# Four graph layers on one core: tiles numbered by edge count, node work moved into the two convolutions' loops, sums 128 columns apart

## Chip, core and metric

One core of a Trainium2 chip. The metric is the device time of one execution in microseconds (us). PE is TensorE, DVE VectorE, ACT ScalarE, POOL GpSimd, SP SyncE, which here issues DMAs. 0.3% of this kernel's time is about 29 us.

## What is computed

Four layers on a graph of 6,250 nodes with 128 features and 100,000 edges; behind each, `x = layernorm(x + layer(x))`. The change concerns the first layer, two graph convolutions, and the node work next to it:

```python
deg = segment_sum(w2, dst2); dinv = rsqrt(deg); norm = dinv[src2] * w2 * dinv[dst2]
conv(x, W, b) = segment_sum(norm[:, None] * (x @ W)[src], dst) + b
h = relu(conv(x, W1, b1)); h = relu(conv(h, W2, b2)); x = layernorm(x + h @ Wfc + bfc)
```

Layer two (gat) begins with a layernorm with gain and shift, a product with `W_in` and two narrow products for its scores. It, layer three (hgt) and layer four (l3) gather rows by edge too.

## The kernel before, in words

The nodes lie in 49 tiles of 128 (the last one partial), in the order of their numbers, and `x_cur` holds them all in SBUF, tile beside tile. Stages follow one another, each closed by `new_stage()`, a barrier of all engines. First all inputs are loaded and the edges are brought into order: a histogram stage (its DVE chain at L403 to L417) counts the edges of each tile, a sort stage places each edge's record, and a stage in front of the first convolution ("back": products L993, store of the table L931) makes the table `t0 = dinv * (x @ W1)` in HBM. Edges sorted by target fill 832 columns of 128, each column within one tile; a list in SBUF (`d_tile`) tells which.

A convolution (`convolve`, 1643 to 2983 and 3015 to 4351 us) runs through these columns, eight at a time, here called a half; four halves make one turn of its loop, 26 turns, 104 halves. For each half:

- DVE copies weights (L1115), makes eight one-hot matrices (L1123), adds the sums of the half before to the accumulator `acc_gcn` (L787, two adds of 4 tiles each, four columns' window), copies the indices for the gathers three halves on (L718), and makes the operands of a histogram (L1134, L898). That histogram, for the layers by source, is extra work that both convolutions carry along.
- POOL issues eight indirect DMAs (L732), each of 128 rows of the table, into one of four buffers.
- PE clears two windows in PSUM (L775), multiplies each column's one-hot matrix with the gathered rows (L778), and does twenty matmuls for the histogram (L1163, L1165).
- ACT makes the other operands of the histogram (L1093, L1096, L1101) once PE has done those of the half before last.

POOL's gathers of a half wait for its index tile and a free buffer; an add waits for PE's sums; PE's products wait for the landed rows and the one-hot matrices. Every engine's order is the order of its program.

Behind the first convolution a stage (n1: L1185, L1193, store L1206) makes `t1` in groups of seven tiles; behind the second come decode (L1222 to L1253), which unpacks the histogram, and n2, the rest of layer one and the beginning of gat, in seven groups of seven tiles: scaling, transposes, products with W2, Wfc, W_in and w_uv, two layernorms (`Norm`: moments L819, L823, L825 on DVE, a power of -0.5 on POOL L841, scaling L829, L831). Later stages are gat, n3, hgt, n4, l3 and n5; n5 is the last layernorm and the store of the result. The first load of `x` is one DMA of 48 tiles on SP, waited for by the stage's first DVE step (L267) together with all other loads.

## Time and profile before

| | |
|---|---|
| median of three runs | 9587.02 us (9570.67 to 9599.79) |
| profiled execution, its time / span | 9603.7 / 9601.9 us |
| mean granted PE clock | 0.688 |
| busy: PE, DVE, POOL, ACT | 5412.9, 4543.4, 4959.1, 3198.8 us |
| first, second convolution | 1340, 1336 us |
| n1, n2, n5 | 32, 164, 74 us |

Busy times are those of the whole span; engines overlap, so they don't add up to it. A row of a timeline gives start and duration in us, the engine, the line, the instruction with what it writes and reads, and in brackets how long the engine was idle before it and what the profile takes for the cause.

### The profile page before, as it was taken

The numbers are of one execution on the slowest core, as the hardware profiler recorded it, in microseconds if no ns is written. First come the engines' busy times: TensorE is split into PE (matmuls) and PEld (weight loads), VectorE is DVE, ScalarE is ACT, GpSimd is POOL, SyncE is SP. The second block draws the span as 40 slices with busy tenths as digits, with TensorE's granted clock in tenths as the row PEclk, the third lists the DMA queues.
The fourth block names the chain that finished last, engine by engine and source line by source line (L and its number), as shares of the span: only waits on it lengthen the run. The fifth ranks groups of instructions, "written<-read, shape, count | busy, mean of one in ns | idle before, by whom it ended". The sixth has DMA issues, their size and how long they took to land. (4 is left out here: it accounts for less than half of the span.)

```text
span 9601.9 us, 114633 instructions
## 1 busy us (share of the span) xinstructions
PE 5412.9 (56%) x26553; PEld 3895.7 (41%) x26554; DVE 4543.4 (47%) x11882; ACT 3198.8 (33%) x7471; POOL 4959.1 (52%) x4989
## 2 busy tenths in 40 slices
PE   6666665555554555555144344873544556677774
PEld 4444443333333333334133333433444444455553
DVE  7455454444444444446343334433444446555556
ACT  0111111333332333331133323443444443344442
POOL 0555554666665666662555554015555540366664
PEclk6555556677776677776555666996767767788887
DMA  1111111111112111121445445345555562455555
GB/s 44 38 41 41 37 40 45 41 41 42 42 41 48 40 42 41 41 41 35 119 133 143 133 132 126 105 155 152 166 163 161 171 153 62 143 175 177 175 176 133
DMA packets 809342, 920.09 MB, mean 96 GB/s; under 512 B 116834, under 2 KB 646762, under 8 KB 809002
## 3 DMA queue, kind: packets, MB, share of 16 engines
q0 software_dynamic: 198144, 441.54, 18.2%
q1 hardware_dynamic: 394794, 368.51, 12.3%
q10 hardware_dynamic: 216320, 109.07, 3.9%
q8 instruction: 36, 0.59, 0.0%
q14 instruction: 48, 0.39, 0.0%
HBM read 724.85 MB, written 193.87 MB: 96 GB/s over the span
## 5 line engine op out<-in xcount | busy, mean ns | idle before, releaser
L732 POOL DMA_INDIRECT arena<-t,stage_idx x3328 | 3284.4, 987 | 2410.7 <-DVE stage_idx L718 1014.3
L778 PE MATMUL ps<-arena 128*128 128x128 f32 (+2 forms) x8320 | 1839.8, 370 | 597.1 <-issue 517.5
L787 DVE TENSOR_TENSOR arena<-arena,ps 128x512 f32 (+2 forms) x1040 | 834.5, 802 | 2418.5 <-DMA d_rec<-arena 1257.8
L778 PEld LDWEIGHTS ps<-arena 128*128 128x128 f32 x8320 | 1559.1, 250 | 841.1 <-issue 743.5
L775 PE MATMUL ps<-int_tmp 128*128 128x256 bf16 (+2 forms) x2080 | 571.4, 365 | 1161.3 <-issue 615.4
L688 POOL DMA_INDIRECT d_rec<-arena x784 | 769.5, 982 | 765.6 <-DVE arena L591 530.3
L2422 POOL DMA_INDIRECT arena<-t,stage_idx x832 | 828.0, 995 | 445.1 <-issue 222.2
L1163 PE MATMUL ps<-arena 128*128 128x416 f16 x3328 | 847.1, 388 | 367.1 <-issue 365.8
L1622 PE MATMUL ps<-arena 128*128 x2496 | 391.8, 300 | 711.8 <-DVE arena L1848 371.9
L775 PEld LDWEIGHTS ps<-int_tmp 128*128 128x128 bf16 x2080 | 177.8, 111 | 1336.9 <-issue 764.4
L1622 PEld LDWEIGHTS ps<-arena 128*128 128x128 f32 (+1 forms) x2496 | 357.1, 213 | 761.5 <-issue 743.7
L1101 ACT ACTIVATE arena<-arena 128x128 f16<-128x128 f16 x1664 | 662.5, 480 | 6.9
L1093 ACT ACTIVATE arena<-arena 128x24 f32 (+1 forms) x208 | 45.8, 220 | 1723.0 <-remote 1398.0
L1163 PEld LDWEIGHTS ps<-arena 128*128 128x128 f16 x3328 | 318.1, 108 | 676.4 <-issue 553.0
L841 POOL TENSOR_TENSOR small<-small,neg_half 128x7 f32<-128x7 f32 x35 | 58.5, 1673 | 940.7 <-DVEq L826 940.7
L649 PE MATMUL ps<-arena 128*128 128x49 f32 x1568 | 347.3, 407 | 325.4 <-DVE arena L540 294.5
L1527 ACT ACTIVATE arena<-iota_row,stage_lw 128x128 f32<-128x128 f32 x1664 | 508.6, 388 | 6.8
L649 PEld LDWEIGHTS ps<-arena 128*128 128x128 f32 x1568 | 336.0, 325 | 378.9 <-issue 377.2
L1123 DVE TENSOR_SCALAR arena<-iota_row,stage_lw 128x128 f32<-128x128 f32 x1664 | 469.8, 368 | 7.6
L2455 ACT ACTIVATE arena<-iota_row,small 128x128 f32<-128x128 f32 x832 | 254.6, 388 | 600.9 <-DMA s_loT<-arena 465.6
L2473 PE MATMUL ps<-arena 128*128 x1664 | 283.6, 324 | 158.9 <-issue 156.3
L2519 DVE TENSOR_TENSOR arena<-ps,arena 128x512 f32<-128x512 f32 x208 | 143.1, 688 | 453.8 <-DMA arena<-t,stage_idx 307.8
(383 smaller groups left out, 8267.3 us busy)
## 6 DMA issues: line engine op xcount, KB each, us to landing
spill<-arena ACTq DMA_DIRECT2D x208, 512.0 KB
arena<-spill SPq DMA_DIRECT2D x208, 512.0 KB
arena<-t,stage_idx POOLq DMA_INDIRECT x4160
arena<-d_loT SPq DMA_DIRECT2D x208, 256.0 KB
arena<-s_loT SPq DMA_DIRECT2D x104, 512.0 KB
arena<-key_d SPq DMA_DIRECT2D x98, 512.0 KB
t<-arena SPq DMA_DIRECT2D x98, 512.0 KB, 2.9
d_rec<-arena POOLq DMA_INDIRECT x784
```

The costliest lines, as they stand in the source:

```text
L649: last = nc.tensor.matmul(pick_bank(b)[:, i * NT:(i + 1) * NT], at_loT[:, b, i * EC:(i + 1) * EC], run, start=True, stop=True)
L688: pool.indirect_dma_start(out=d_rec[:, :], out_offset=bass.IndirectOffsetOnAxis(ap=row[:, 8 * b + i:8 * b + i + 1], axis=0), in_=recs_st[: ...
L732: pool.indirect_dma_start(out=rows[r][:, i, :], out_offset=None, in_=table, in_offset=bass.IndirectOffsetOnAxis(ap=stage_idx[:, 8 * r + i: ...
L775: nc.tensor.matmul(half[:, :, 0:self.width], zeros16[:, 0:P], self.blank, start=True, stop=False, skip_group_check=True)
L778: return nc.tensor.matmul(self.banks[i // 4][:, bass.ds(self.slot[i], self.width)], weights, rows, start=False, stop=False, skip_group_che ...
L787: nc.vector.tensor_tensor(at, at, got, ALU.add).then_inc(self.added, 1)
L1101: last = nc.scalar.activation(at_r[:, b, a, j], far[:, b, j], ACT.Relu, bias=place_st[:, b, 2 + 2 * a, j:j + 1], scale=place_st[:, b, 3 + ...
L1123: one_hot = nc.vector.tensor_scalar(at[:, s, :], iota_row[:, :], lw_st[:, s, 0:1], lw_st[:, s, 1:2], ALU.is_equal, ALU.mult)
L1163: nc.tensor.matmul(place_bank(a, z), at_r[:, b, a, j], at_q[:, b, j, z * Q_W:(z + 1) * Q_W], start=False, stop=False, skip_group_check=True)
L1527: last = nc.scalar.activation(at[:, b, i], iota_row[:, :], ACT.Abs, bias=minus_lo[:, 8 * b + i:8 * b + i + 1])
L1622: last = nc.tensor.matmul(looked_up(b, z)[:, (i - 4 * z) * tab_w:(i - 4 * z + 1) * tab_w], hot_T[:, b, i * P:(i + 1) * P], source[:, bass. ...
L2422: pool.indirect_dma_start(out=rows[:, i, :], out_offset=None, in_=t4, in_offset=bass.IndirectOffsetOnAxis(ap=stage_idx[:, i:i + 1], axis=0 ...
```

## The change

- The histogram stage ranks the tiles by their number of columns, smallest first (the partial tile stays last), and keeps the ranking as a one-hot matrix `rank_hot` and as a row of numbers. All tiles in SBUF stand in this order from then on; tables in HBM keep the old one. So x and each table are loaded and stored tile by tile, at addresses that SP reads from the row of numbers (`numbers`), and dinv, the degrees and the node types are put in order by matmuls with `rank_hot`. x is loaded in the sort stage, one tile a turn.
- For sums 128 wide the four tiles of a window lie 128 columns apart in PSUM instead of 256, so that a window takes one bank and is cleared by one matmul of 512 columns. Two banks come free.
- Because small tiles come first, tile t is complete once 16 (t + 6) columns are done. The loop of each convolution does the node work of one tile every two halves, from the fourth turn on, for 45 tiles; four tiles are left for the end. `FirstNodes` takes the place of n1. `SecondNodes` takes the place of n2: eleven steps of a tile, one per half, so that several tiles are under way at once. Each engine does its steps at the end of its half. The square root is now taken on ACT, followed by a reciprocal and one correction on DVE, instead of a power on POOL.
- Both convolutions' turns 3 to 5 and 25 are written out, the others stay in loops.
- The power for `inv` moves from decode into n3. In n5 the last scaling moves from DVE to ACT.

```diff
-                load(xt[:, 0:NT - 1, :], t["x"][0:(NT - 1) * P, :].rearrange("(t p) f -> p t f", p=P))
...
+                    if i == 0:
+                        step(nc.vector.scalar_tensor_tensor(size_row, n_chunks, 64.0, iota_row[:, 0:NT], ALU.mult, ALU.add))
+                        step(nc.vector.memset(size_row[:, NT - 1:NT], 1.0e6))
+                    dve.wait_ge(base_p, PICKS * i + 2)
+                    if i == 0:
+                        step(nc.vector.tensor_copy(size_col[0:NT], ps[0:NT, 2048:2049]))
+                        step(nc.vector.tensor_scalar(goes_before[0:NT], size_row[0:NT], size_col[0:NT, 0:1], None, ALU.is_gt))
+                    step(nc.vector.tensor_copy(number_col[0:NT], ps[0:NT, 2049:2050]))
+                    step(nc.vector.tensor_scalar(moved[0:NT], goes_before[0:NT], number_col[0:NT, 0:1], None, ALU.mult))
+                    dve.wait_ge(base_p, PICKS * i + 3)
+                    step(nc.vector.tensor_copy(first_chunk, ps[:, 2112:2112 + NT]))
                     if i == 0:
                         step(nc.vector.scalar_tensor_tensor(start, first_chunk, float(P), bank(3, NT), ALU.mult, ALU.add))
+                        step(nc.vector.tensor_copy(rank_col[0:NT], ps[0:NT, 2051:2052]))
+                        step(nc.vector.tensor_scalar(rank_hot, iota_row[0:NT, 0:NT], rank_col[0:NT, 0:1], None, ALU.is_equal))
...
+                    keys(k)
+                    number, = numbers(sp, k, 1, NT - 2)
+                    sp.dma_start(x_cur[:, bass.ds(D * k, D)], t["x"][bass.ds(P * number, P), :]).then_inc(x_in, 16)
...
+                self.pitch, self.row = (SLOT, SLOT_ROW) if width > D else (D, CLOSE_ROW)
+                each = 4 * self.pitch
+                self.banks = [ps[:, bank_of * 512 + z * each:bank_of * 512 + (z + 1) * each] for z in range(2)]
+                self.blank = bcast_mid(zeros16[:, 0:width], 512 // self.pitch)
...
+                for y in range(4 * self.pitch // 512):
+                    half = self.banks[z][:, 512 * y:512 * (y + 1)].rearrange("p (r f) -> p r f", f=self.pitch)
...
+                    for i, number in enumerate(numbers(sp, GT * k, GT)):
+                        sp.dma_start(t0[bass.ds(P * number, P), :], acc_gcn[:, bass.ds(GC * k + D * i, D)]).then_inc(t0_out, 16)
...
+                nc.tensor.transpose(ps[0:NT, 3072:3072 + P], dinv[:, :], ident[:, :]).then_inc(order_up, 1)
+                pe.wait_ge(order_T, 1)
+                nc.tensor.matmul(ps[:, 3584:3584 + NT], dinv_T, rank_hot, start=True, stop=True).then_inc(order_up, 1)
...
+                nc.vector.tensor_scalar(hi_sd_int, keys_sorted, -HALF, 1.0 / P, ALU.add, ALU.mult).then_inc(v_back, 1)
                 dve.wait_ge(v_back, 2)
+                nc.vector.tensor_scalar(hi_sd, hi_sd_int, float(NT - 1), None, ALU.min).then_inc(v_back, 1)
...
+        START, DONE = 6, 45
+        def with_nodes(eng, body):
+            body(0, False)
+            with eng.Fori(1, 3) as k:
+                body(k, False)
+            for k in range(3, 6):
+                body(k, True)
+            with eng.Fori(6, TURNS4 - 1) as k:
+                body(k, True)
+            body(TURNS4 - 1, True)
...
+                                nodes.vector(dve, 2 * k + r // 2 - START, b)
+                    with_nodes(dve, body)
...
+        class FirstNodes:
+            def __init__(self, sums):
+                self.sums = sums
+                self.summed, self.out, self.stored = sem("n1_sum"), sem("n1_out"), sem("n1_dma")
+                self.h = scratch(NODES_AT, REST * D)
+            def biased(self, dve, t, w):
+                for i in range(w):
+                    one = nc.vector.scalar_tensor_tensor(self.h[:, D * i:D * (i + 1)], of_tiles(acc_gcn, t + i), dinv[:, bass.ds(t + i, 1)], bias["L0_gnn_b1"],
+                                                         ALU.mult, ALU.add)
+                one.then_inc(self.summed, 1)
+            def clipped(self, act, t, w):
+                for i in range(w):
+                    one = nc.scalar.activation(of_tiles(acc_gcn, t + i), self.h[:, D * i:D * (i + 1)], ACT.Relu, scale=dinv[:, bass.ds(t + i, 1)])
+                one.then_inc(self.out, 1)
+            def vector(self, dve, t, b):
+                if b == 0 and underway(t):
+                    need(dve, self.out, t)
+                    dve.wait_ge(self.sums.added, 4 * (t + START))
+                    settle(nc.vector)
+                    self.biased(dve, t, 1)
+            def vector_tail(self, dve):
+                dve.wait_ge(self.out, DONE)
+                dve.wait_ge(self.sums.added, 2 * HALVES)
+                self.biased(dve, DONE, REST)
+            def scalar(self, act, t, b):
+                if b == 0 and underway(t):
+                    act.wait_ge(self.summed, t + 1)
+                    settle(nc.scalar)
+                    self.clipped(act, t, 1)
+            def scalar_tail(self, act):
+                act.wait_ge(self.summed, DONE + 1)
+                self.clipped(act, DONE, REST)
+            def tensor(self, pe, t, b):
+                pass
...
+        class SecondNodes:
+            R_STEPS, X_STEPS, Z_STEPS = 4, 8, 7
+            STEPS = 11
+            TAIL = 2 * (DONE + 1)
+            NO_RAISE, NO_LOWER, NO_STEP = (98, 102), (0, 99, 102), (1, 100)
...
+            def vector(self, dve, m, b):
+                at = ((9, m - 4), (7, m - 3), (5, m - 2), (3, m - 1)) if b else ((10, m - 5), (0, m))
+                self.vector_step(dve, 2 * m + b, [(h, t, 1) for h, t in at if underway(t)])
+            def vector_tail(self, dve):
+                for s in range(self.TAIL, self.TAIL + self.STEPS):
+                    self.vector_step(dve, s, self.in_tail(s, (0, 3, 5, 7, 9, 10)))
+                nc.vector.tensor_copy(v_tab, self.v_new)
+            def vector_step(self, dve, s, todo):
+                if not todo:
+                    return
+                need(dve, self.raised, self.before(s, self.NO_RAISE))
+                need(dve, self.lowered, self.before(s, self.NO_LOWER))
+                settle(nc.vector)
+                for h, t, w in todo:
+                    if h == 0:
+                        self.scaled_sums(dve, t, w)
+                    elif h == 3:
+                        self.added_up(dve, t, w)
+                    elif h == 5:
+                        self.normalized(dve, t, w)
+                    elif h == 7:
+                        self.normalized_again(dve, t, w)
+                    elif h == 9:
+                        self.feature_rows(dve, t, w)
+                    else:
+                        self.score_rows(dve, t, w)
+                dve.sem_inc(self.stepped, 1)
...
+            def moments(self, step, of, j, w):
+                for i in range(w):
+                    one = nc.vector.bn_stats(self.parts[j][:, i, :], of[:, D * i:D * (i + 1)])
+                step(one)
+                settle(nc.vector)
+                for i in range(w):
+                    one = nc.vector.bn_aggr(self.stats[j][:, i, :], self.parts[j][:, i, :])
+                step(one)
+                step(nc.vector.tensor_scalar(self.arg[j][:, 0:w], self.stats[j][:, 0:w, 1], EPS, None, ALU.add))
+            def added_up(self, dve, t, w):
+                step = Chain(dve, self.r_v, self.R_STEPS * t)
+                step(nc.vector.tensor_tensor(self.r[:, 0:D * w], self.vectors_bank(0, w), of_tiles(x_cur, t, w), ALU.add))
+                self.moments(step, self.r, 0, w)
+                assert step.n == self.R_STEPS
+            def shifted(self, step, out_ap, of, j, w):
+                root, near, arg = self.root[:, 0:w], self.near[:, 0:w], self.arg[j][:, 0:w]
+                step(nc.vector.reciprocal(root, self.dev[j][:, 0:w]))
+                step(nc.vector.scalar_tensor_tensor(near, arg, -0.5, root, ALU.mult, ALU.mult))
+                step(nc.vector.tensor_tensor(near, near, root, ALU.mult))
+                step(nc.vector.scalar_tensor_tensor(root, near, 1.5, root, ALU.add, ALU.mult))
+                for i in range(w):
+                    one = nc.vector.tensor_scalar(out_ap[:, D * i:D * (i + 1)], of[:, D * i:D * (i + 1)], self.stats[j][:, i, 0:1], self.root[:, i:i + 1],
+                                                  ALU.subtract, ALU.mult)
+                step(one)
+            def normalized(self, dve, t, w):
+                step = Chain(dve, self.x_v, self.X_STEPS * t)
+                x = of_tiles(x_cur, t, w)
+                self.shifted(step, x, self.r, 0, w)
+                settle(nc.vector)
+                self.moments(step, x, 1, w)
+                assert step.n == self.X_STEPS
+            def normalized_again(self, dve, t, w):
+                step = Chain(dve, self.z_v, self.Z_STEPS * t)
+                z = self.z[:, 0:D * w]
+                self.shifted(step, z, of_tiles(x_cur, t, w), 1, w)
+                step(nc.vector.tensor_tensor(tiled(z), tiled(z), bcast_mid(bias["L1_gnn_ln_gamma"], w), ALU.mult))
+                step(nc.vector.tensor_tensor(tiled(z), tiled(z), bcast_mid(bias["L1_gnn_ln_beta"], w), ALU.add))
+                assert step.n == self.Z_STEPS
...
+            def scalar(self, act, m, b):
+                at = ((9, m - 4), (1, m)) if b else ((8, m - 4), (6, m - 3), (4, m - 2), (2, m - 1))
+                self.scalar_step(act, 2 * m + b, [(h, t, 1) for h, t in at if underway(t)])
...
+                    if h == 1:
+                        last = nc.scalar.activation(self.aT[:, 0:D * w], self.acts_bank(0, w), ACT.Copy)
+                    elif h == 2:
+                        last = nc.scalar.activation(self.hT[:, 0:D * w], self.acts_bank(1, w), ACT.Relu, bias=col["L0_gnn_b2"])
+                    elif h in (4, 6):
+                        last = nc.scalar.activation(self.dev[h == 6][:, 0:w], self.arg[h == 6][:, 0:w], ACT.Sqrt)
+                    elif h == 8:
+                        last = nc.scalar.activation(self.zT[:, 0:D * w], self.acts_bank(2, w), ACT.Copy)
+                    else:
+                        last = nc.scalar.activation(self.xiT[:, 0:D * w], self.acts_bank(3, w), ACT.Identity, bias=col["L1_gnn_b_in"])
+                last.then_inc(self.lowered, 1)
...
+            def tensor(self, pe, m, b):
+                at = ((9, m - 4), (7, m - 3), (1, m)) if b else ((8, m - 4), (2, m - 1), (0, m))
+                self.tensor_step(pe, 2 * m + b, [(h, t, 1) for h, t in at if underway(t)])
...
+                need(pe, self.stepped, self.before(s + 1, self.NO_STEP))
+                need(pe, self.lowered, self.before(s + 1, self.NO_LOWER))
...
+        convolve("c1", t0, 0, FirstNodes)
+        convolve("c2", t1, 1, SecondNodes)
...
+                nc.tensor.transpose(ps[0:NT, 1024:1024 + P], small[:, 0:NT], ident[:, :]).then_inc(d_deg, 1)
+                pe.wait_ge(d_v, 9)
+                nc.tensor.matmul(ps[:, 1536:1536 + NT], deg_T, rank_hot, start=True, stop=True).then_inc(d_deg, 1)
...
+                nc.gpsimd.tensor_tensor(inv[:, :], inv[:, :], neg_half[:, 0:NT], ALU.pow)
...
-                    norm.scale(step, tiled(r[k % 2]), cols(x_cur, k), k, 0)
-                    dve.sem_inc(out_rdy, 1)
+                    dve.wait_ge(norm.root, k + 1)
+                    need(dve, out_rdy, k - 1)
+                    nc.vector.tensor_copy(scale[k % 2], small[:, 32:32 + GT]).then_inc(shifts, 1)
+                    nc.vector.scalar_tensor_tensor(shift[k % 2], norm.stats[:, :, 0], -1.0, small[:, 32:32 + GT], ALU.mult, ALU.mult).then_inc(shifts, 1)
...
+                    act.wait_ge(shifts, 2 * k + 2)
+                    for i in range(GT):
+                        n = GT * k + i
+                        one = nc.scalar.activation(x_cur[:, n * D:(n + 1) * D], r[k % 3][:, i * D:(i + 1) * D], ACT.Identity, bias=shift[k % 2][:, i:i + 1],
+                                                   scale=scale[k % 2][:, i:i + 1])
+                    one.then_inc(out_rdy, 1)
...
+                    for i, number in enumerate(numbers(sp, GT * k, count, NT - 2)):
+                        sp.dma_start(out[bass.ds(P * number, P), :], x_cur[:, bass.ds(GC * k + D * i, D)]).then_inc(out_dma, 16)
...
```

## Rows read from the trace of the kernel before

**Rows 1.** Table by stages: microseconds, busy time (instructions) of each engine, PE clock, DMA.
```profile
1643.00:2983.00 1340.00, 775.88 (x4160) 503.84 (x4160) 575.27 (x1874) 485.96 (x1352) 829.38 (x832) 0.71 0.18 41
2983.00:3015.00 32.00, 0.59 (x2) 0.14 (x2) 27.65 (x117) 4.71 (x14) 3.20 (x3) 0.53 0.38 105
3015.00:4351.00 1336.00, 773.87 (x4151) 501.13 (x4152) 570.66 (x1855) 480.89 (x1339) 829.74 (x830) 0.70 0.18 41
...
4366.00:4530.00 164.00, 104.55 (x448) 74.41 (x448) 115.71 (x305) 26.94 (x28) 25.46 (x14) 0.71 0.07 21
4530.00:6039.00 1509.00, 581.57 (x3197) 482.09 (x3197) 585.60 (x1375) 449.54 (x1233) 811.85 (x832) 0.60 0.49 130
...
6438.00:8004.00 1566.00, 754.29 (x4062) 663.58 (x4063) 689.12 (x1267) 681.83 (x1452) 809.20 (x831) 0.69 0.55 157
...
8278.00:9528.00 1250.00, 885.66 (x3744) 655.67 (x3744) 659.99 (x935) 611.89 (x1248) 822.88 (x827) 0.83 0.59 175
```

**Rows 2.** Waits, first convolution, 1700 to 2950: engine, line, releaser: total, times, longest.
```profile
DVE arena L787 <- DMA d_rec<-arena: 634.0, 63, 27.4
...
POOL arena L732 <- DVE stage_idx L718: 238.9, 53, 9.4
```

**Rows 3.** Timeline, 2018 to 2040: start, duration, engine, line, instruction [idle time before].
```profile
2020.85 1.28 ACT L1096 ACTIVATE arena<-iota_row,arena 128x128 f16<-128x128 f32 x4
...
2026.84 0.51 PE L1163 MATMUL ps<-arena 128*128 128x416 f16 x1 [1.90 <-issue]
...
2032.34 0.94 POOL L732 DMA_INDIRECT arena<-t,stage_idx  x1 [0.30 <-issue]
2034.01 0.69 DVE L787 TENSOR_TENSOR arena<-arena,ps 128x512 f32 x1 [12.79 <-DMA d_rec<-arena]
...
2036.89 0.16 DVE L718 COPY stage_idx<-d_src 128x8 int32 x1
...
2037.89 1.02 POOL L732 DMA_INDIRECT arena<-t,stage_idx  x1 [4.60 <-DVE stage_idx L718]
```

**Rows 4.** Timeline, 18 to 66: the x load and the first cast.
```profile
20.65 10.60 SPq L204 DMA_DIRECT2D x_cur<-in_x  x2
36.88 1.56 DVE L267 CAST arena<-arena 128x2688 f32<-128x2688 int32 x1 [28.87 <-DMA x_cur<-in_x]
```

**Rows 5.** Timeline, 186 to 212: one way through PE in the histogram chain.
```profile
202.42 0.21 DVE L407 TENSOR_TENSOR arena<-arena 128x49 f32<-128x49 f32 x1
...
203.11 0.15 DVE L413 COPY arena<-ps 49x1 f32<-49x1 f32 x1 [0.24 <-PE ps L451]
```

**Rows 6.** Timeline, 2976 to 3020: from the first convolution to the second.
```profile
2981.96 0.21 PE L1165 MATMUL ps<-arena 128*128 128x49 bf16 x1
...
2988.14 1.93 DVE L1185 SCALAR_TENSOR_TENSOR arena<-arena,dinv,bias_sb 128x128 f32<-128x128 f32 x7
...
3010.24 0.18 DVE L721 COPY stage_idx<-d_src 128x24 int32<-128x24 int32 x1 [4.10 <-PEq L107]
```

**Rows 7.** Timeline, 4352 to 4400 and 4522 to 4548: ends of the second node stage, first group.
```profile
4366.89 1.09 DVE L1272 TENSOR_TENSOR arena<-arena,dinv 128x896 f32<-128x896 f32 x1 [4.00 <-PEq L107]
...
4393.10 1.36 PEld L859 LDWEIGHTS ps<-ident,arena 128*128 128x128 f32 x7 [5.77 <-DVEq L1303]
...
4529.03 0.18 DVE L721 COPY stage_idx<-d_src 128x24 int32<-128x24 int32 x1 [4.26 <-PEq L107]
```

**Rows 8.** Instruction groups: table loads; second node stage: count, busy, mean ns.
```profile
L362 ACT ACT_TABLE_LOAD x1 | 1.3, 1283 | 48.2 <-PEq L107 48.2
...
L866 PE MATMUL ps<-w_sb,arena 128*128 128x128 f32 x196 | 36.3, 359 | 7.7 <-ACT arena L1344 7.7
...
L819 DVE BATCH_NORM_STATS2 small<-arena 128x6 f32<-128x128 f32 x98 | 20.4, 279 | 0.5
...
L825 DVE TENSOR_SCALAR small<-small 128x7 f32<-128x7 f32 x14 | 2.4, 171 | 0.5
```

**Rows 9.** Instruction groups of the last stage, 9528 to 9602.
```profile
L829 DVE TENSOR_TENSOR arena<-arena,small 128x896 f32<-128x896 f32 x7 | 7.7, 1097 | 0.4 <-DVE small L825 0.2
```

455 lines of the change are left out of this document (247 added, 208 removed).

## The prediction

> **What bounds the kernel now.** I read the table by stages first [rows 1]. No engine is full in any stage: in a convolution (1643 to 2983 and 3015 to 4351) PE is busy for 776 us, POOL for 829 and DVE for 575 out of 1340. Behind each convolution stands a stage of node work that nothing covers, 32 us and 164 us long, in which one or two engines work in turn. Those stages are what the change wants to dissolve, so I asked what sets the pace of the loops that shall take the work in.
>
> A loop turn handles eight columns at a time ("a half" below): 104 halves in 1340 us, 12.9 us each. The waits [rows 2] give two clues: POOL waits 239 us for the index tile that DVE writes, and DVE waits 634 us ahead of the add of the sums (the releaser named there, a transfer long done, is not the true one). The timeline [rows 3] shows how these close into a circle. POOL issues sixteen gathers, two halves, in about 20 us (1.25 us each), then stops for some 4.6 us. PE works at speed for the first part of such a burst; later its records have gaps of up to 1.9 us with nothing to wait for ("issue"). DVE meanwhile stands for 12.8 us ahead of its add. The add comes 1.7 us after the last gather was issued, then the second add, then the index copy at 2036.89, then POOL goes on at 2037.89. So a pair of halves costs 20 us of POOL's issue plus a pause, 25.8 us in all (1340/52), and the pause is the way PE's sums, DVE's adds, index copy. Work that falls inside the burst is free; work that falls on that way costs its full length. That is the question on which the forecast hangs.
>
> **The change part by part.** The sum is made against the profiled execution's own 9603.7 us; the median of the runs, 9587.0, is 0.17% below it, and the result is carried over by that factor.
>
> *x load.* The 3.1 MB load leaves the first stage, where DVE's first cast waits for it until 36.88, while its issue began at 20.65 [rows 4]. Without it the cast can start some 2 to 5 us after 20.65, when the last small load lands. Bounds: the 10.6 us in which the queue issues it, and 16.2 us to the issue's start. I take -13.5. The tile loads now ride in the sort stage behind the keys, one small issue a turn: 0.
>
> *Ranking.* In the histogram stage's last chain a dependent 49-column step costs about 0.25 us and a way through PE and back about 0.5 us [rows 5]. The first list gets seven steps more, each list one more way through PE, with two to three small matmuls on it: 7 x 0.25 + 2 x 0.9 + 0.4 = +4 (bounds 3 and 7).
>
> *Stage ahead of the first convolution.* In front of PE's first product stand a transpose, an ACT copy, a matmul and a DVE copy, about 2 us. Two more 832-wide DVE steps and two more 1-row steps follow, 0.3 to 1.0 us each, partly in DVE's waits. The last group's store becomes seven, at 0.4 us an issue, behind the last product; the stage's end shifts by that. +5 (2 to 8).
>
> *First node stage.* From PE's last matmul of the first convolution (2982.2) to the second's first DVE step (3010.24) lie 28.0 us [rows 6]. What stays: four tiles at 0.28 us on DVE and 0.32 us on ACT [rows 3, 6], four stores with a register load each (I take 1 us per store), and the 4.1 us from the last DVE step to the next stage's first: about 10. So -18 (-14 to -21).
>
> *Second node stage.* It goes from 4366.89 to the gat stage's first step at 4529.03 [rows 7]: -162.
>
> *Its tail.* Eleven lock-step turns over DVE, ACT and PE stay behind the second convolution, four tiles wide, with tiles 41 to 44 finishing in them. The first group of seven tiles needs 26.2 us from its first step to the transposes of the normed rows (4366.89 to 4393.10 [rows 7]) and some 12 us more to its scores, by the same chain; four tiles make the wide terms shorter, not the handoffs, and the store follows. +34 (24 to 45).
>
> *Decode, n3, n4.* The power of 49 columns moves from decode into n3's start on POOL, where it must end before the first norm's power; degree takes two small ways through PE. Small tile stores in n3 and n4 lie beside the engines' work. Together +3 (0 to 6).
>
> *n5.* Per group two 1.1 us steps leave DVE [rows 9] and two of about 0.2 us come, seven groups; the ACT steps run beside. That gives 6 x 1.9 = 11 us, less some 4 us at the end, where the last group's seven ACT steps and seven stores follow one another instead of two steps and two stores. -7 (-12 to -3).
>
> Sum without the loops: -13.5 + 4 + 5 - 18 - 162 + 34 + 3 - 7 = -154.5.
>
> *First convolution's loop.* One clear of 512 columns stands for two of 256, the same columns, so 0. Every second half gets one DVE step (0.28 us) and one ACT step, both for data long there. At most 0.6 us for each of 45 pairs, at least nothing: +5. Bodies 3 to 5 unrolled instead of looped: new code once, 0.
>
> *Second convolution's loop.* Here the price is unknown, and it is paid 45 times. Per pair of halves DVE gets about 24 small steps. The odd half has twenty in a chain: at 0.17 to 0.28 us [rows 8] plus the gap of a dependent step, 4.7 us. The even half has four, 1.1 us. ACT gets six and PE seven fp32 matmuls of about 0.36 us [rows 8], at the end of the halves. Each step of DVE waits for PE's and ACT's step of the half before; queued behind it on DVE are the next half's weights, both adds and the index copy, for which POOL waits. Cover: DVE stands idle 12.8 us within a burst [rows 3]. If the step finishes there, the price is 0. But PE's own step comes behind its crawling histogram, so PE may deliver only when the burst is over; then the DVE step falls into the pause, at 1.1 us or 4.7 us according to the half. Lower bound 0, upper bound 5.8 us per pair. The nearest rows are the other gather loops, which have more handoffs per half: gat 1509/104 = 14.5 us and hgt 15.1 us a half, that is 3.3 and 4.4 us more per pair, while l3, with more work on PE, needs 12.0 us a half, 1.7 us less per pair [rows 1]. So engine time alone doesn't cost, handoffs do. With the pause hit in half of the pairs, by either step equally often: 0.5 x (1.1 + 4.7)/2 = 1.5 us, 45 x 1.5 = +68.
>
> Total -154.5 + 5 + 68 = -81.5, so 9522 on the profiled execution's scale and **9506 us** on that of the runs. With a price p per pair the time is (9603.7 - 149.5 + 45 p) x 0.9983.
>
> The execution before holds one table load on ACT, 1.28 us [rows 8]; the new loop calls a square root on ACT twice a pair, between copies and clips. The Trainium skill, "ScalarE: Activation LUTs", section "Table sets: the hidden batching unit", says that the square root has a set of its own, unlike exp, that a change of set is a load of about 2.7 us, and that cheap functions are in every set. By that, the advice to batch by set would count against this loop only if the cheap functions did not follow; as they do, it makes two loads in all (the first root, and gat's first exp), an estimate of 5 us by the page and 2.6 us by the row. The sum does without them.
>
> **The rivals.** Fully hidden: the node steps always fit into the burst, p under 0.7. For it: DVE's 12.8 us of idle time against 5.8 us of steps. Against it: the signals from PE come late just there. Time 9438 to 9469.
>
> On the other side: the node step takes the place of the wait it was meant to fill. PE's node step ends after the burst, DVE's twenty-step chain then stands ahead of the adds and the index copy in most pauses, and POOL starts later each time. The break-even is at p = 3.3; at hgt's 4.4 the time is 9635, at the bound of 5.8 it is 9698. For it: the order written into DVE's queue and the pauses of gat and hgt. Against it: PE's step can be through before its slow part, and an odd chain that starts when a burst starts has 10 us until POOL needs the next index.
>
> Table reloads: ACT reloads its table twice a pair, 2 x 1.28 x 45 = 115 us of ACT time. ACT is busy 9.3 us in a pair of 25.8 (486/52 [rows 1]), so at most the part in the pause costs; if it all did, 9438 + 115 = 9553. The page named above speaks against it.
>
> **How the numbers follow.** What a measurement of this kernel can tell from no change is about 0.3%, 29 us. Chances: fully hidden 0.22; partly hidden, p from 0.7 to 2.7 (9469 to 9558), 0.45, the reloads (0.04) within it; p from 2.7 to 4.0, no measurable change, 0.13; p above, slower, 0.20. So faster 0.67, same 0.13, slower 0.20. The likeliest case's own range is 9465 to 9560. The range of 8 in 10 reaches from the fully hidden case, a few us below for the bounds of the tails, to just past hgt's price: 9430 to 9635.
>
> **What would show it.** In the profile after: the first cast near 23 us; no DVE stage of 23 us between the convolutions; decode followed at once by gat, some 34 us of small alternating steps ahead of decode; the last stage near 67 us. The first convolution should keep its 1340 us within 20. The second's length decides: 1340 is the hidden case, 1408 mine, 1490 break-even, and POOL's pauses there (4.6 us now) show whether the index copy comes late behind the node steps. I am wrong if PE's seven matmuls or DVE's chain change the pattern of two halves per burst, or if unrolled bodies cost more than their first passage.

## The result, and the profile after

The changed kernel takes 9713.1 us (median of 9 runs, 9683.5 to 9728.7), the kernel before, on the same chip, 9594.1 (10 runs): a ratio of 1.0121, 95% interval 1.0105 to 1.0137. It is slower by 1.2%, where 9506 us and a gain of 0.8% had been forecast; the time lies outside the range given. The profiled execution took 9699.0 us.

The table by stages of the kernel after, with the columns of [rows 1]. The row from 3021.7 to 4558.1 now holds the second convolution and its node work.

```profile
0.00:38.00 38.00, 7.41 (x34) 5.88 (x35) 13.63 (x25) 0.00 (x0) 0.51 (x6) 0.99 0.40 94
38.00:214.10 176.10, 133.35 (x924) 95.31 (x924) 145.44 (x349) 7.14 (x5) 0.82 (x1) 0.50 0.02 10
214.10:1614.70 1400.60, 839.93 (x4026) 632.28 (x4026) 705.52 (x2569) 211.32 (x392) 781.22 (x785) 0.54 0.18 40
1614.70:1671.80 57.10, 33.58 (x195) 27.82 (x195) 27.13 (x45) 6.69 (x8) 0.83 (x1) 0.83 0.32 91
1671.80:3021.70 1349.90, 761.38 (x3952) 501.29 (x3952) 586.30 (x1922) 503.87 (x1401) 832.60 (x832) 0.71 0.19 43
3021.70:4558.10 1536.40, 866.29 (x4528) 591.70 (x4528) 818.20 (x2999) 538.84 (x1629) 840.10 (x832) 0.70 0.17 38
...
4572.30:6110.60 1538.30, 592.86 (x3198) 491.13 (x3198) 584.64 (x1378) 451.10 (x1234) 808.50 (x832) 0.59 0.48 128
...
6507.30:8090.30 1583.00, 744.70 (x4028) 655.28 (x4028) 685.63 (x1249) 677.36 (x1441) 813.32 (x832) 0.68 0.55 155
...
9632.80:9699.00 66.20, 0.00 (x0) 0.00 (x0) 45.49 (x182) 19.60 (x49) 10.38 (x7) 0.50 0.30 97
```

Cut at the same barriers, the two traces give this bill (span after minus span before: 97.1 us; "forecast" are the terms of the sum):

| stage | before, us | after, us | difference | forecast |
|---|---|---|---|---|
| load | 47.8 | 38.0 | -9.8 | -13.5 |
| histogram, ranking | 171.0 | 176.1 | +5.1 | +4 |
| sort | 1383.1 | 1400.6 | +17.5 | 0 |
| stage ahead of the convolutions | 42.6 | 57.1 | +14.5 | +5 |
| first convolution and its node work | 1365.4 | 1349.9 | -15.5 | -13 |
| second convolution's loop, with tail | 1342.6 | 1536.4 | +193.8 | +102 |
| second node stage | 162.0 | none | -162.0 | -162 |
| gat | 1510.8 | 1538.3 | +27.5 | 0 |
| hgt | 1553.8 | 1583.0 | +29.2 | 0 |
| last stage | 73.6 | 66.2 | -7.4 | -7 |
| decode, n3, n4, l3 | | | +4.2 | +3 |

The stages that were to be dissolved are dissolved, and most small terms came out. Two things ate the gain. The second convolution grew by more than the node stage that it absorbed. And gat and hgt, whose code the change doesn't touch, lost 57 us, of which the forecast knew nothing.

Where does the second convolution lose? Its granted clock is 0.70 as before [rows 1], and POOL's sixteen gathers are still issued in some 20.8 us. What grew is POOL's pauses. Counted from the gathers' rows, first gather to last, the pauses of over 1 us sum to 251 us before (45 of them, median 6.0; the 4.6 of [rows 3] is a short one) and to 385 after (49, median 8.2). That is 134 of the 138 us by which the loop grew. The pattern changed too: before, 13 of the bursts hold 24 gathers, three halves, so that fewer pauses are needed; after, two do. The timeline of one pair, in the kernel after (columns of [rows 3]; L1444 to L1473 and L1428 to L1438 are the odd half's chain on DVE, L1525 the end of PE's node step of the even half, L1506 ACT's node step, L1263 to L1265 PE's place histogram, L1212 the next half's weights, L831 the adds, L769 the index copy, L783 the gathers):

```profile
3638.04 0.27 PE L1525 MATMUL ps<-ident,arena 128*128 128x128 f32 x1
...
3643.57 0.37 ACT L1506 ACTIVATE arena<-ps,col_sb 128x128 f32<-128x128 f32 x1 [11.83 <-remote]
...
3643.73 0.29 DVE L1473 TENSOR_TENSOR arena<-ps,bias_sb 128x128 f32<-128x128 f32 x1 [5.06 <-remote]
...
3645.60 0.20 PE L1265 MATMUL ps<-arena 128*128 128x49 bf16 x1 [1.47 <-issue]
...
3649.13 0.29 DVE L1428 BATCH_NORM_STATS2 arena<-arena 128x6 f32<-128x128 f32 x1 [0.87 <-issue]
3649.82 0.94 POOL L783 DMA_INDIRECT arena<-t,stage_idx  x1 [0.30 <-issue]
3650.50 0.51 PE L1263 MATMUL ps<-arena 128*128 128x416 f16 x1 [2.29 <-issue]
3651.93 0.18 DVE L1432 BATCH_NORM_AGGREGATE arena<-arena 128x2 f32<-128x6 f32 x1 [2.50 <-issue]
...
3653.33 0.15 DVE L1434 TENSOR_SCALAR arena<-arena 128x1 f32<-128x1 f32 x1 [1.22 <-issue]
...
3654.24 0.17 DVE L1212 COPY stage_lw<-d_lw 128x16 f32 x1 [0.76 <-DVE arena L1434]
...
3657.71 0.68 DVE L831 TENSOR_TENSOR arena<-arena,ps 128x512 f32 x1
3658.31 0.16 DVE L769 COPY stage_idx<-d_src 128x8 int32 x1
...
3659.34 1.82 POOL L783 DMA_INDIRECT arena<-t,stage_idx  x1 [8.57 <-DVE stage_idx L769]
```

DVE stands 5.06 us ahead of the chain's first step, ACT 11.83 us ahead of its own, and the two start within 0.2 us of each other: both wait for PE's step of the even half. By PE's rows, whose ends are modelled, that step is over at 3638.31. Its signal stands in the trace at 3643.46, 5 us later, and so in most pairs (3.7 to 6.1 us). The chain so begins 13.7 us into the burst, and its end falls into the stretch where PE's records have gaps ("issue", 1.47 and 2.29 us). There DVE's own records have such gaps too: 0.87, 2.50 and 1.22 us ahead of steps of 0.15 to 0.29. The last step ends 3.7 us after POOL's last gather began, and only then come weights, adds and the index copy that POOL is waiting for. From its first start to its last end the chain takes 9.75 us here; over the 35 pairs counted between 3260 and 4480 it is 10.4 at the median, where the sum had 4.7.

PE's signals came late in the kernel before, too. There the products of the half whose sums DVE adds at 2034.01 [rows 3] end, by their rows, at 2019.51 and 2020.63, and their signals stand in the trace at 2033.86 and 2036.05:

```profile
2018.43 1.08 PE L778 MATMUL ps<-arena 128*128 128x128 f32 x8
...
2019.57 1.06 PE L778 MATMUL ps<-arena 128*128 128x128 f32 x8
```

So PE's rows alone don't tell when DVE may go on: work that looks done early in a burst is told of late. Why is not shown. The waits of the kernel after, second convolution, 3400 to 4480, say the same in sum (columns of [rows 2]):

```profile
ACT arena L1506 <- remote: 423.9, 37, 14.0
...
POOL arena L783 <- DVE stage_idx L769: 317.3, 62, 8.9
...
DVE arena L1473 <- remote: 164.0, 37, 7.2
```

### The profile page after: what moved, and what is told of

It reads as the page before. It is cut to its first block and busy times, and to the rows that moved or that the text cites. A ratio compares the mean times of both kernels' runs of the same rounds, so it can differ in the third digit from the quotient of the medians.

```text
span 9699.0 us, 118192 instructions
## 1 busy us (share of the span) xinstructions
PE 5394.8 (56%) x26286; PEld 3922.9 (40%) x26287; DVE 4655.0 (48%) x12672; ACT 3265.6 (34%) x7820; POOL 4949.1 (51%) x4975
## 5 line engine op out<-in xcount | busy, mean ns | idle before, releaser
L783 POOL DMA_INDIRECT arena<-t,stage_idx x3328 | 3294.5, 990 | 2661.8 <-DVE stage_idx L769 1240.4
L822 PEld LDWEIGHTS ps<-arena 128*128 128x128 f32 x8320 | 1602.8, 254 | 640.0 <-issue 531.8
L831 DVE TENSOR_TENSOR arena<-arena,ps 128x512 f32 (+2 forms) x1040 | 833.7, 802 | 1815.9 <-DMA d_rec<-arena 800.7
L819 PE MATMUL ps<-int_tmp 128*128 128x512 bf16 (+1 forms) x1664 | 587.2, 423 | 1198.7 <-DVE arena L831 603.3
L1263 PE MATMUL ps<-arena 128*128 128x416 f16 x3328 | 838.3, 380 | 535.4 <-issue 534.2
L819 PEld LDWEIGHTS ps<-int_tmp 128*128 128x128 bf16 x1664 | 153.9, 112 | 1367.0 <-DVE arena L831 684.4
L1263 PEld LDWEIGHTS ps<-arena 128*128 128x128 f16 x3328 | 314.5, 106 | 844.6 <-issue 716.0
L700 PEld LDWEIGHTS ps<-arena 128*128 128x128 f32 x1568 | 336.5, 325 | 468.1 <-issue 466.0
L885 POOL TENSOR_TENSOR small<-small,neg_half 128x7 f32<-128x7 f32 x21 | 32.1, 1527 | 707.3 <-DVEq L870 707.3
L2715 PEld LDWEIGHTS ps<-arena 128*128 128x128 f32 x1664 | 260.6, 231 | 213.8 <-issue 207.6
```

Of the source, the lines that this page charges most:

```text
L700: last = nc.tensor.matmul(pick_bank(b)[:, i * NT:(i + 1) * NT], at_loT[:, b, i * EC:(i + 1) * EC], run, start=True, stop=True)
L783: pool.indirect_dma_start(out=rows[r][:, i, :], out_offset=None, in_=table, in_offset=bass.IndirectOffsetOnAxis(ap=stage_idx[:, 8 * r + i: ...
L819: nc.tensor.matmul(half[:, :, 0:self.width], zeros16[:, 0:P], self.blank, start=True, stop=False, skip_group_check=True)
L822: return nc.tensor.matmul(self.banks[i // 4][:, bass.ds(self.slot[i], self.width)], weights, rows, start=False, stop=False, skip_group_che ...
L831: nc.vector.tensor_tensor(at, at, got, ALU.add).then_inc(self.added, 1)
L1263: nc.tensor.matmul(place_bank(a, z), at_r[:, b, a, j], at_q[:, b, j, z * Q_W:(z + 1) * Q_W], start=False, stop=False, skip_group_check=True)
```

## The experiments

Ratios are to runs of the kernel before on the same chip (medians 9605 for e1 to e4, 9740 for e5 to e8, 9578 for e9 to e12, 9613 for e13 to e15). Chips and executions differ: three profiles of kernels with the sort stage of before have it at 1349, 1383 and 1421 us. A difference of 18 us there is no finding; what counts below are the stages that the edit is about. The chip of e5 to e8 is slower than the others, so its stages are compared with each other.

The second convolution in two parts, from its first gather to its last ("loop") and from there to the stage's end ("behind"), with POOL's pauses of over 1 us in the loop:

| run | loop, us | behind, us | pauses: number, sum in us |
|---|---|---|---|
| before | 1324.9 | 16.4 | 45, 251 |
| after | 1463.1 | 71.8 | 49, 385 |
| e1, no node work | 1322.6 | 20.4 | 47, 251 |
| e2, short chain | 1372.1 | 58.6 | 48, 292 |
| e3, DVE's step early | 1438.4 | 88.9 | 83, 402 |
| e13, chain without wait | 1377.0 | 67.5 | 50, 293 |
| e14, the same, early | 1382.1 | 88.2 | 74, 346 |

**What the second convolution's node work costs in all.** e1 leaves out the steps and the tail; rows of zeros are stored.

```diff
-        convolve("c2", t1, 1, SecondNodes)
+        convolve("c2", t1, 1, NoNodes)   # no steps, no tail, rows of zeros
```

> The changed kernel without the node work of the second convolution: its steps in the loop and its tail are left out, and the rows stored for gat are zeros. All else stays. What it gives is the bill of that work alone. In the changed kernel this convolution takes 1536 us to the next barrier, 194 more than before; a pair of halves takes 29.2 us in its loop instead of 25.5. If the steps are the whole cause, the loop returns to 25.5 us a pair and 1343 us, and the time is near 9713 - 194 = 9520. If clears of 512 columns, the written-out bodies or the narrower windows cost something of their own, the pairs stay above 26 us. gat and hgt, 27 and 29 us slower in the changed kernel, tell by the way whether their loss hangs on the node steps (back to 1511 and 1554) or on something else (1538 and 1583).

Measured: 9458.5 us, ratio 0.9845 (0.9828 to 0.9861); the second convolution 1344.4 us, a pair of halves 25.5. So the whole excess of 194 us is the node work's; new banks for the sums, unrolled bodies and stores by number cost the loop nothing.

**What hangs on DVE's chain.** e2 leaves out the norms of the single tiles: each of the chain's three parts becomes one fill. PE's and ACT's steps and all signals stay.

```diff
             def added_up(self, dve, t, w):
+                if w == 1:
+                    nc.vector.memset(self.arg[0][:, 0:1], 1.0).then_inc(self.r_v, self.R_STEPS)
+                    dve.wait_ge(self.r_v, self.R_STEPS * (t + 1))
+                    return
```

> In the loop of the second convolution, DVE's chain of an odd half is cut from twenty dependent steps to four (the two norms are left out there: three fills stand for them); all handoffs between DVE, ACT and PE and all their own steps stay. Theory A, the chain stands ahead of the adds and the index copy: the pause falls from 8.5 us to about 5, a pair from 29.2 to about 26, the time to 9713 - 40 x 3.3 - 8 in the tail, near 9575. Theory B, the late signals and PE's seven matmuls are the price, not the chain: the pairs stay above 28 us and the time above 9670.

Measured: 9544.1, ratio 0.9939 (0.9921 to 0.9958); the second convolution 1432.2. The short chain takes 104 of the 194 us away, 91 of them in the loop. Of the 90 that stay, 47 lie in the loop and 42 behind it.

**Whether an earlier place cures it.** In e3 DVE's node step stands right behind the index copy, ahead of the place masks; in e6 PE's step also stands ahead of its place histogram.

```diff
                             stage_index(d_src, staged, n + RING - 1, (r + RING - 1) % RING)
+                            if with_them:
+                                nodes.vector(dve, 2 * k + r // 2 - START, b)
...
-                            if with_them:
-                                nodes.vector(dve, 2 * k + r // 2 - START, b)
```

> In both convolutions DVE's node step moves from the end of a half, behind the histogram operands, to the place right behind the index copy. Nothing else changes. Theory A: the chain now starts with a burst of gathers and not in its slow part, and is through before the next adds; the pause returns to about 5 us, a pair to about 26, the time to about 9585. Theory B: PE's signal of the step before is what comes late, or PE's histogram now waits for operands behind the chain; pairs stay at 29 us or more, the time at 9700 or above.

> PE's node step, too, moves forward: behind the products of the half and ahead of its histogram; DVE's stands right behind the index copy, as in the run before. Theory B, what hurts is that PE's signal comes behind the histogram, in the slow part of the burst: pairs fall from 29 to 27 us or less, the time to 9620 or less. Theory A', the chain and the adds are one queue on DVE whatever their order, and PE now waits for DVE's chain ahead of its histogram: pairs stay at 29 us, the time at 9700 or above.

Measured: e3 9704.7, ratio 1.0103 (1.0087 to 1.0120), second convolution 1528.8; e6 9785.3, ratio 1.0056 (1.0034 to 1.0077), second convolution 1522.9. In e3 the loop is 25 us shorter and the stretch behind it 17 longer, which leaves 8 of 194, and the first convolution pays more than that back (1364.0 against 1349.9). Its bursts break up: 57 of them hold one half only. e6's stage can't be set beside the kernel after directly, since its chip is slower: e7 (below), in effect e2 again, takes 1447.5 there for 1432.1. By that difference the kernel after would take some 1552 on this chip, an estimate, and e6 is 29 below; its first convolution, 1384.1, is 15 to 17 above that of e5 and e7 (1369.1 and 1366.7). So the order inside a half moves part of the price from place to place and removes little of it.

**Lateness or length.** e13 keeps the twenty steps, in place and size, on constants in columns of their own, and drops their wait for PE and ACT; e14 also moves them as in e3.

```diff
-                need(dve, self.raised, self.before(s, self.NO_RAISE))
-                need(dve, self.lowered, self.before(s, self.NO_LOWER))
+                if not all(h in (3, 5, 7, 9) and w == 1 for h, t, w in todo):
+                    need(dve, self.raised, self.before(s, self.NO_RAISE))
+                    need(dve, self.lowered, self.before(s, self.NO_LOWER))
...
-                step(nc.vector.tensor_tensor(self.r[:, 0:D * w], self.vectors_bank(0, w), of_tiles(x_cur, t, w), ALU.add))
+                step(nc.vector.tensor_tensor(r[:, 0:D * w], self.A[:, D:2 * D] if w == 1 else self.vectors_bank(0, w), of_tiles(x_cur, t, w), ALU.add))
...
```

> The changed kernel with all twenty DVE steps of the odd half kept, in their place and of their sizes, but working on constants in columns of their own, so that they wait neither for PE's matmuls nor for ACT (left out: the use of those results, so the rows of the second table are not those of the reference); PE, ACT and the even half's steps stay in lock step. The run without the chain had the second convolution with its tail at 1432 us, the changed kernel 1536. Theory A, the lateness of the signals: the chain costs because PE and ACT deliver only at the end of a burst, so that it starts there and POOL's index stands behind it. Without the wait it runs while POOL still issues: stage 1430 to 1465, time 9610 to 9645. Theory B, the length of the chain: its twenty dependent steps cost their own time on DVE wherever they begin, because DVE's other work behind them is what POOL waits for: stage 1515 to 1540, time 9690 to 9715. Between the two: the part that is missing from 1536 is the wait's, the rest the length's.

> As the run without the waits, and the chain stands right behind the index copy, ahead of DVE's wait for ACT's place data and of its own place masks. Theory A: the chain was free already without the waits, so the place changes little: stage within 15 us of that run. Theory B: the chain needs room ahead of the next index copy, and an earlier place gives it the idle time of DVE (some 5 us of wait in this place): stage 40 us or more below the run without the waits, towards 1450 to 1490.

Measured: e13 9624.9, ratio 1.0015 (1.0006 to 1.0024), second convolution 1446.0. The same twenty steps, without the wait, cost 14 us more than the short chain, which waits (5 in the loop, 9 behind it), and 90 us less than with it (86 in the loop). So neither the wait alone nor the length alone is the price: a short chain that starts late costs little, as does a long one that starts early. It takes a long chain that starts late. The timeline of e13, DVE, one pair (L1482 is the chain's first step, L1441 its last):

```profile
3627.28 0.30 DVE L769 COPY stage_idx<-d_src 128x8 int32 x1
...
3629.25 0.28 DVE L1482 TENSOR_TENSOR arena<-arena,bias_sb 128x128 f32<-128x128 f32 x1
...
3635.68 0.15 DVE L1441 TENSOR_SCALAR arena<-arena 128x1 f32<-128x1 f32 x1 [0.47 <-DVE arena L1439]
...
3646.52 0.16 DVE L769 COPY stage_idx<-d_src 128x8 int32 x1
```

Here the chain begins 2 us behind the index copy and is through after 6.6 us, with 10.7 us left until the next index copy: it lies in DVE's idle time. In the kernel after it begins when PE's signal comes, 7.1 us behind the index copy, and ends 4.8 us ahead of the next, with the weights, masks and adds still to be done. POOL's wait for the index fell too, from 317 us in a stretch of 1080 to 225 in one of 990 (waits of e13, 3410 to 4400):

```profile
POOL arena L783 <- DVE stage_idx L769: 224.6, 56, 7.4
```

e14: 9660.9, ratio 1.0053 (1.0039 to 1.0068), second convolution 1471.8. Neither theory's number: the length's gain of 40 us did not come, and a loss of 26 us did, 21 of it behind the last gather and 5 in the loop. The first convolution, whose step moved too, lost 11 (1368 against 1357). That a chain ahead of the masks delays them, and PE with them, would fit; it was not shown. The old place is the better one.

**Whether gat and hgt suffer from the order of the tiles or from the node work.** e4 sets the sizes by which tiles are ranked to zero, so that every tile keeps its number; e5 takes the second convolution's node work back into a stage of its own.

```diff
-                        step(nc.vector.scalar_tensor_tensor(size_row, n_chunks, 64.0, iota_row[:, 0:NT], ALU.mult, ALU.add))   # e4
+                        step(nc.vector.scalar_tensor_tensor(size_row, n_chunks, 0.0, iota_row[:, 0:NT], ALU.mult, ALU.add))
```

> The tiles keep their numbers' order: one constant in the ranking is zero, so the ranking is the identity, while its whole machinery stays. Theory C, the ordering itself costs gat and hgt their 27 and 29 us (and the sort its 17): they return to 1511 and 1554 us, the time falls by 55 to 75 us to about 9650. Theory D, their loss has another cause, such as a different phase between the engines or another place of the code: they stay at 1538 and 1583 within 10 us, and the time at 9713 within 20.

> The changed kernel with the second convolution's node work taken out of its loop and put back into a stage of its own behind decode, as before, the rows stored tile by tile. Nothing is left out. The run without that work took 9458 us; the stage costs 162: near 9620, 0.2% above the kernel before, with the convolution at 1344 us. gat and hgt tell what their loss hangs on: at 1509 and 1558 it comes with the node work in the loop of an earlier stage, at 1538 and 1583 (then the time is near 9675) it comes with real values in the tables, which the run without the node work did not have.

Measured: e4 9701.9, ratio 1.0095 (1.0079 to 1.0112), gat 1544.0, hgt 1585.9: not the order. e5 9759.4, ratio 1.0021 (1.0012 to 1.0031), second convolution 1350.8, node stage 168.4, but gat 1552.8 and hgt 1601.6, against 1527.8 and 1574.3 in e8 (below) on the same chip: not the node work in the loop either. In e1 and e2 the two stages had been as fast as before (1509 and 1558; 1498 and 1557). What e1, e2 and the kernel before share against the rest was found in the transfers. Queue rows of the gat stage (packets, MB, share), first the kernel before, then the kernel after, and under each DVE's wait ahead of the line that stands in front of the index copy:

```profile
q14 instruction: 10, 0.08, 0.0%
...
DVE arena L1848 <- issue: 8.2, 20, 0.6
```

```profile
q14 instruction: 61, 0.50, 0.1%
...
DVE arena L2087 <- issue: 44.6, 12, 4.7
```

Code is fetched again and again: five packets of 8192 bytes in each of the loop's turns (115 us), where the kernel before fetches the loop once. DVE's records number 314 in a turn, and the five packets part them, in most turns, into about 121, 131, 15, 7 and 41. That the packets are DVE's is a guess from the first two; the runs below, whose fills stand on DVE alone, confirm it. Once a turn DVE stands some 3.7 us (44.6/12) with nothing to wait for, and behind the held instruction stands the index copy. The loop's code is the same in both kernels; what differs is how much DVE code lies ahead of it.

A first test of this failed. e7 is e2 with 181 empty instructions on DVE at the start of decode, as many as e2's cut had taken out; had the place of the code counted, gat and hgt were to return to 1538 and 1583. They did not: 1520.8 and 1573.9, with 10 and 12 packets (9636.9 us in all, ratio 0.9899, 0.9882 to 0.9915). But the empty instructions left no row in the trace, and decode took 14.2 us with and without them: by the trace no code was moved, and e7 decides nothing. It does show how far a ratio can shift from chip to chip, 0.9899 here and 0.9939 in e2.

Three runs test it with instructions that execute, each with nothing but fills of one column ahead of the decode on DVE.

```diff
             def _(dve):
+                for z in range(72):            # e9: 72, e10: 128; e11: 56, in the kernel before
+                    nc.vector.memset(arena[:, 20000 + z:20001 + z], 0.0)
                 step = Chain(dve, d_v)
```

In e9 and e10 the fills fall on 72 and 112 of the 392 columns of gat's table of scores, whose values so change; kind and number of the instructions behind don't.

> The changed kernel with 72 fills of one column each ahead of the decode stage's work on DVE (some 5 to 8 us of DVE time in that stage, nothing else changed). Open is why gat and hgt, whose code is the same, take 1536 and 1583 us after the change and 1511 and 1554 before. Seen so far: in gat the kernel after has 61 packets of instructions on one queue where the kernel before has 8 to 10, each of 8192 bytes, and the stretches of DVE between two of them hold some 120 to 130 of its rows; the runs without this loss (before, the second convolution without node work, the short chain) differ from those with it in the length of DVE's code ahead of gat. Theory place of code: with 72 more instructions in front, DVE's gat loop begins at about the same offset within 8192 bytes as in the kernel before, so the packets fall to about 10 per stage, gat to 1510 (plus or minus 5), hgt to 1556, and the time to about 9713 - 53 + 6 = 9666. Rival, the contents of the tables or another difference of the change: packets and both stages stay, time 9715 to 9722.

> The control: the changed kernel with 128 such fills, which moves the following DVE code by one whole packet of 8192 bytes if an instruction has 64. Theory place of code: the offset is the old one, so the packets stay at about 61 and gat and hgt stay at 1536 and 1583. If instead any fills in this place cured gat and hgt, these would fall to 1510 and 1556 here too.

> The kernel before with 56 such fills at the same place, which puts its DVE gat loop at the offset that the kernel after has. Theory place of code: gat and hgt of the kernel before slow down with nothing else touched, gat 1511 to about 1538, hgt 1554 to about 1583, packets of instructions 8 to about 60 in each, time + 55 + 5 = about 9655 where the kernel before has 9597 (ratio 1.006). Rival: only the fills' own time, +4 to +6 us (ratio 1.0005).

Measured: e9 9634.5, ratio 1.0060 (1.0036 to 1.0084); gat 1508.0, hgt 1557.8. e10, the control, 9718.8 in a single execution; gat 1544.4, hgt 1578.0. e11, the kernel before with 56 fills, 9619.6, ratio 1.0048 (1.0033 to 1.0064); gat 1521.4, hgt 1574.2, in a profile of its fastest execution (9588.6). The same two rows, of e9, then of e11:

```profile
q14 instruction: 10, 0.08, 0.0%
...
DVE arena L2089 <- issue: 5.6, 12, 0.5
```

```profile
q14 instruction: 61, 0.50, 0.1%
...
DVE arena L1850 <- issue: 40.5, 15, 4.7
```

The cure works on the kernel after, the damage can be done to the kernel before, and a shift by 128 instructions changes nothing (61 packets). That fits 128 instructions to a packet, 64 bytes each by 8192/128, an estimate. In all seventeen profiles the two go together: on each chip every gat stage with 61 packets (1521 to 1565 us) is longer than every one with 10 or 11 (1497 to 1528). The cause is shown: the place of DVE's code. Five packets are twice the loop's own length, so part of what is fetched in a turn is fetched twice or not executed; which, is not shown.

The Trainium skill, "Runtime: NRT & Kernel Launch", section "Instruction fetch mechanics", tells of the mechanism: an engine's instruction memory is a small queue refilled by blocks, and a taken branch to a place outside what it holds stops the engine for a fetch. The trace agrees in kind: a loop that is some 20 KB long (314 x 64, the same estimate) is kept or fetched anew according to where it begins. The page gives blocks of 16 KiB; here the packets of this queue have 8 KiB, and the control with half a block of the page left all as it was; the measurement, of one execution, speaks for 8.

**Whether the index copy alone sets the pace.** e8 is the kernel before with the index copy ahead of the second add.

```diff
                                 if adds and i % 4 == 3:
+                                    if i == 7:
+                                        stage_index(d_src, staged, n + RING - 1, (r + RING - 1) % RING)
                                     dve.wait_ge(mm, 2 * n - 2 + i // 4 + 1)
```

> The kernel before, with one exchange in both convolutions: DVE copies the indices of the half after next but one as soon as PE's second sum is there, ahead of the second add (0.69 us) and not behind it. If the pause is the way sums, adds, index copy, as the prediction said, each pause shortens by 0.6 to 0.7 us, each convolution by 30 to 36 us, the time to about 9540. If POOL's start is set by something else, the convolutions stay within 10 us.

Measured: 9730.0, ratio 0.9991 (0.9982 to 1.0001), no difference that can be told. The trace shows why. POOL's first gather behind a pause starts 0.83 us after the index copy's end in both kernels, so the index copy does release it. But each convolution has 60 pauses of over 1 us here, where the profile of the kernel before, from another chip, has 47 and 45. No burst of 24 gathers is left, so what each pause gains their number loses. The pace hangs on how many halves a burst holds as much as on the length of a pause; why the bursts changed is not shown.

**A version made from what was learnt.** e12 keeps the first convolution's node work in its loop, has the second's in a stage of its own, keeps the old order of tiles and stores the first table by groups, and places DVE's code by 60 fills. e15 is e12 with x read by one load behind the first keys of the sort stage.

```diff
-                    number, = numbers(sp, k, 1, NT - 2)          # e15
-                    sp.dma_start(x_cur[:, bass.ds(D * k, D)], t["x"][bass.ds(P * number, P), :]).then_inc(x_in, 16)
+                keys(0)
+                sp.dma_start(x_cur[:, 0:(NT - 1) * D].rearrange("p (t f) -> p t f", f=D),
+                             t["x"][0:(NT - 1) * P, :].rearrange("(t p) f -> p t f", p=P)).then_inc(x_in, 16)
```

> A version made from what was learnt: node work of the first convolution kept inside its loop, that of the second convolution back in a stage of its own, tables stored by groups in the old order of tiles, 60 fills ahead of the decode so that DVE's gat loop has the old offset. By the bill of the stages against the kernel before: load -10, histogram +5, first convolution and its node stage -15, n2 +6, last stage -7, fills +5, gat and hgt 0: about -16 to -20 us, ratio 0.998. If gat and hgt stay slow: +35, ratio 1.004.

> The version with the second convolution's node work back in a stage of its own, with x read by one load of 3.1 MB behind the first keys of the sort stage in place of 48 tile loads, one each turn. Open is whether the tile loads, forecast at nothing, cost part of the sort stage (1397 to 1415 us with them in nine profiles, 1349, 1383 and 1421 in three profiles without). If they do, the stage falls to 1350 to 1390 and the ratio to the kernel before to 0.996 to 0.999. If not, it stays near 1405 and the ratio near 1.001.

Measured: e12 9595.1, ratio 1.0019 (1.0006 to 1.0032); gat 1513.9, hgt 1557.4, stage ahead of the convolutions 45.9 (57 with stores by number). e15 9611.3, ratio 0.9998 (0.9989 to 1.0007); sort 1408.7, as with tile loads (1408.6 in e13, on the same chip). So the tile loads cost the sort nothing, as forecast, and e15 is level with the kernel before. No version here that does all the work beats it.

## Why the prediction was wrong, step by step

**The step that failed first: "With the pause hit in half of the pairs, by either step equally often: 0.5 x (1.1 + 4.7)/2 = 1.5 us".** From the first gather to the last the loop took 1463 us after (3023.2 to 4486.3) and 1325 before (3011.2 to 4336.1): +138, over 45 tiles 3.1 us a pair, not 1.5. The term was +138 in place of +68. The mechanism had been named: PE delivers late, DVE's step then falls into the pause. What was wrong was to think this a matter of chance. The odd half's chain comes late in nearly every pair, at the median 13 us into the burst; e13 shows what hangs on it: without the wait the loop is 86 us shorter. For this chain the lateness is not that of PE's place behind its histogram, as the prediction had it: by its rows PE's step is over some 5 us before its signal comes, and e6, with that step ahead of the histogram, gained little. The prediction's argument against this case, that "PE's step can be through before its slow part", was true of the rows and of no use. And the chain's 4.7 us, taken from rows of an undisturbed stage, are too little there: 10.4 at the median, as late in a burst DVE itself has gaps of up to 2.5 us between steps. The sign named at the end, a change in "the pattern of two halves per burst", came as well, though before the change 13 bursts had held three. The rival on the other side had this mechanism, at a price of 4.4; the price came out at 3.1, just under its break-even of 3.3, and would alone have given no measurable change.

**The tail: +34 forecast.** From the last gather to the stage's end 71.8 us after, 16.4 before: +55, outside the bounds of 24 to 45. Tiles 41 to 44 come through one by one ahead of the group of four, so that the tail is a run of handoffs, 42 us from its first step to its last copy (DVE, kernel after):

```profile
4510.60 0.87 DVE L1421 TENSOR_SCALAR arena<-arena,dinv 128x128 f32<-128x128 f32 x4
...
4552.67 0.36 DVE L1393 COPY arena<-arena 128x392 f32<-128x392 f32 x1
```

**gat and hgt: nothing forecast, +57 measured**, by the place of DVE's code (e9 to e11). The unrolled bodies, "new code once", were costed at zero in the loop that has them, which held; that added code could slow loops behind it had no term and no rival, and the last line's "if unrolled bodies cost more than their first passage" comes nearest. Loop, tail and place are 70, 21 and 57 us of the 179 by which the sum was off. The sort's 17.5 lie within what that stage differs by without any edit.

**The stage ahead of the first convolution: +5 forecast, +14.5 measured.** The stores of single tiles with an address from a register take 0.78 us each on the average of 28 in SP's queue (21.85/28), not the 0.4 assumed: within a group one follows the other after 0.56 us, and ahead of each group of seven SP loads the seven numbers, 0.93 to 1.48 us. The last ends 9.1 us behind PE's last matmul of the stage (1660.5). Kernel after, 1640 to 1676:

```profile
1647.81 21.85 SPq L980 DMA_DIRECT2D t<-arena  x28
```

**Right or nearly so:** the second node stage (-162), the first with its loop (-15.5 for -13), the last stage (-7.4 for -7), the ranking (+5.1 for +4), the load (-9.8 for -13.5: the first cast starts at 26.17, not near 23, and waits for the one tile of x that is still loaded there). One reading was off without effect: the stretch taken for hgt, 1566 us, holds some 12 us of its neighbours; by the stage's own 1553.8 its price is 4.1 a pair, not 4.4.

**The table reloads** did not come. By the Trainium skill, "ScalarE: Activation LUTs", section "Table sets: the hidden batching unit", two loads more in all were estimated. The groups of the kernel after agree in the count, with three loads for one before. Each load takes 1.28 us; the page's figure of about 2.7 is for a whole change of set:

```profile
L378 ACT ACT_TABLE_LOAD x1 | 1.3, 1283 | 38.4 <-PEq L107 38.4
...
L1502 ACT ACT_TABLE_LOAD x1 | 1.3, 1283 | 0.0
...
L1794 ACT ACT_TABLE_LOAD x1 | 1.3, 1283 | 2.1 <-issue 2.1
```

**What stays open.** Of the loop's 138 us, 91 hang on the long chain that starts late; the other 47 belong to ACT's, PE's and the rest of DVE's steps, and to bursts that no longer hold three halves, which no run takes apart. Nor does any the 42 us that stay behind the last gather with the short chain. Whether more halves between producer and consumer would give the right result at e13's pace wasn't tried: it needs a second set of PSUM columns for the node steps. Why PE and DVE have gaps late in a burst of gathers, and why PE's signals come so long after its rows, is not shown.

## What to carry to other kernels

Work put into a loop's idle time is free only if its inputs are there when the idle time begins: ask for each added step which engine's signal starts it and at what point of the loop's period that signal comes (the start of the step that waits for it tells, not the end of the producer's row), before adding up durations. Leaving more than one half between producer and consumer is worth a trial; it was not tried here. And after any change in code length, compare the instruction packets of every loop behind it: here two loops slowed down by some 2% because they moved.

## What the runs showed of the hardware

- Late in a burst of sixteen indirect gathers DVE and PE both issue with gaps of up to 2.5 us and nothing to wait for; the same instructions follow each other within 0.2 us earlier in the burst.
- In the same bursts PE's signals reach the waiting engine long after the rows that send them: 5 us (3638.31 to 3643.46) in the kernel after, 14 us (2019.51 to 2033.86) in the kernel before.
- DVE's loop in gat, 314 instructions, is fetched once or anew each turn, according to its place: 10 or 61 packets of 8192 bytes in gat, 11 or 61 in hgt, about 28 us a stage in the pair of traces compared.
- Stores with their address from a register follow each other after 0.56 us in SP's queue, 0.34 of it the issue; the load of seven numbers ahead of a group of seven takes 0.93 to 1.48 us. With both, 28 stores take 0.78 us each.
